# Two attention layers on 64 small images: values of two head triples in one matmul, keys spread on ScalarE, projections cut in equal halves

## The diff under test

The two halves of a chunk share one value matmul: 96 weight columns (values of both halves) and 72 columns, into rows 0 to 95, of which ScalarE copies the two diagonal blocks, rows 0 to 95 of the second half first, and then rows 0 to 47 of the first half over it. Output weights and z lose their padding to 128 rows. First keys are spread by three ScalarE passes, key by key, right out of PSUM into a ring of 3 x 576 columns for each chunk; VectorE's pass is gone. Each layer's projection is cut into two of 288 columns (q with half of v, k with the other half), in adjacent banks that are read together. Gathers are six DMAs in place of three. Second-layer weights land in the z rings and not in the first layer's staging buffer, so their loads do not wait for it. Banks are assigned anew and the order lists of all engines are new; the lists are left out of the diff. The second scores keep VectorE's spread of the keys.

```diff
     R = w_lora.shape[0]
     RANK = R // E
     G = R + E
+    EVEN = D + D // 2
...
-        o1_w = sb("o1_w", [P, CH, D])
+        o1_w = sb("o1_w", [C, CH, D])
         w2_high = sb("w2_high", [P, 3, G + 3 * D], fp32r)
         w2_low = sb("w2_low", [P, G + 3 * D], fp32r)
         lora_high = sb("lora_high", [R, 3 * D], fp32r)
         lora_low = sb("lora_low", [R, 3 * D], fp32r)
-        o2_w = sb("o2_w", [P, CH, D])
+        o2_w = sb("o2_w", [C, CH, D])
         proj_b = sb("proj_b", [P, D])
         ident = sb("ident", [P, P])
...
         v1 = sbs("v1", [P, HH, PB], n=NW)
         v1x = sbs("v1x", [KEYS, 3, HH * PB], n=NV)
-        k1T = sb("k1T", [C, CH, QRING])
+        k1T = sb("k1T", [C, CH, QRING, HH])
         q1 = sb("q1", [C, CH, 2, QRING])
-        k1 = sbs("k1", [C, CH, 3, KEYS])
         pat = sbs("pat", [KEYS, CP * 3, S])
...
         z2T = sb("z2T", [P, CH, ZRING])
+
...
-        ps_xnT = banks[1][:, 0:2 * P]
-        ps_qk1 = banks[6][:, 0:2 * D]
-        ps_v1 = banks[5][:, 0:D]
+        psum = ctx.enter_context(nc.psum_tensor("psum", [P, 8, 512], fp32))
+        banks = [psum[:, i, :] for i in range(8)]
+        ps_tok = banks[4][:, 0:D]
+        ps_xnT = banks[5][:, 0:2 * P]
+
+        ps_in1 = [banks[2][:, 0:EVEN], banks[3][:, 0:EVEN]]
+        ps_1 = psum[:, 2:3 + 1, 0:EVEN]
+        ps_qk1 = ps_1[:, :, 0:D].rearrange("t b (h d) -> t b h d", d=DH)
+        ps_v1 = ps_1[:, :, D:EVEN]
         ps_t1 = banks[5][0:C, 0:4 * P]
-        ps_s1 = banks[3]
+        ps_s1 = banks[6]
         ps_z1 = banks[7]
-        ps_y1 = banks[1][:, 0:D]
-        ps_x2T = banks[7][:, 0:2 * P]
+        ps_y1 = banks[3][:, 0:D]
+        ps_x2T = banks[2][:, 0:2 * P]
         ps_gate = banks[0][:, 0:G]
-        ps_cat = banks[2][:, 0:2 * P]
-        ps_qk2 = banks[4][:, 0:2 * D]
-        ps_t2 = banks[1][0:C, 0:4 * P]
-        ps_v2 = banks[0][:, G:G + D]
-        ps_s2 = banks[7]
-        ps_sa = banks[3]
-        ps_pT = banks[2]
-        ps_z2 = banks[5]
-        ps_y2 = banks[6][:, 0:D]
+        ps_cat = banks[6][:, 0:2 * P]
+        ps_in2 = [banks[0][:, G:G + EVEN], banks[1][:, G:G + EVEN]]
+        ps_2 = psum[:, 0:1 + 1, G:G + EVEN]
+        ps_qk2 = ps_2[:, :, 0:D]
+        ps_v2 = ps_2[:, :, D:EVEN]
+        ps_t2 = banks[4][0:C, 0:4 * P]
+        ps_s2 = banks[5]
+        ps_sa = banks[7]
+        ps_pT = banks[6]
+        ps_z2 = banks[3]
+        ps_y2 = banks[2][:, 0:D]
 
         x_in = [sem(f"x_in{i}") for i in range(NX)]
...
-                    c = slice(h * PB, (h + 1) * PB)
-                    sp.dma_start(v1x[g % NV][h * S:(h + 1) * S, 0:n // S, c],
+                for h, f in itertools.product(range(HH), range(2)):
+                    c = slice((f * HH + h) * 2 * DH, (f * HH + h + 1) * 2 * DH)
+                    sp.dma_start(v1x[g % NV][h:KEYS:HH, 0:n // S, c],
                                  v1_rows[first:first + n, c].rearrange("(i j) e -> j i e", j=S))\
                         .then_inc(v1_spread[g % NV], 16)
 
...
+                for i in range(2):
+                    sp.dma_start(w2_in[i], w_qkv2[i]).then_inc(qkv2_in, 16)
+                sp.dma_start(w2_in[2][D2:WITH_ONE, :], w_qkv2_rest).then_inc(qkv2_in, 16)
+
+            def load_lora():
+                sp.dma_start(lora_in, w_lora).then_inc(lora_in_set, 16)
 
             def load_last():
                 sp.dma_start(o2_w[:, :, :], w_o2).then_inc(last_in, 16)
...
-            def project_qk1(t):
-                after(own_set, "qk1")
-                after(other_set, "qk1")
-                after(out_set, "o2")
-                issued["qk1"] += 1
+            def project1(b, t):
                 if t == 0:
                     pe.wait_ge(w1_set, 2)
                     pe.wait_ge(w1_first_set, 1)
                     pe.wait_ge(w1_cast[2], 2)
                 pe.wait_ge(x1l_set, t + 1)
-                c = slice(0, 2 * D)
+                c = slice(b * EVEN, (b + 1) * EVEN)
                 x, low = x1h[t % NB], x1l[t % NB]
-                nc.tensor.matmul(ps_qk1, x[:, 0, :], w1_high[:, 0, c], start=True, stop=False)
-                nc.tensor.matmul(ps_qk1, x[:, 0, :], w1_low[:, c], start=False, stop=False)
-                nc.tensor.matmul(ps_qk1, low[:, 0, :], w1_high[:, 0, c], start=False, stop=False)
-                nc.tensor.matmul(ps_qk1, x[:, 1, :], w1_high[:, 1, c], start=False, stop=False)
-                nc.tensor.matmul(ps_qk1, low[0:ONES, 1, :], w1_high[0:ONES, 2, c],
-                                 start=False, stop=True).then_inc(qk1_done, 1)
-
-            def project_v1(t):
-                after(v1_copied, "v1")
+                dst = ps_in1[b]
+                nc.tensor.matmul(dst, x[:, 0, :], w1_high[:, 0, c], start=True, stop=False)
+                nc.tensor.matmul(dst, x[:, 0, :], w1_low[:, c], start=False, stop=False)
+                nc.tensor.matmul(dst, low[:, 0, :], w1_high[:, 0, c], start=False, stop=False)
+                nc.tensor.matmul(dst, x[:, 1, :], w1_high[:, 1, c], start=False, stop=False)
+                return nc.tensor.matmul(dst, low[0:ONES, 1, :], w1_high[0:ONES, 2, c], start=False, stop=True)
+
+            def project_q1(t):
+                after(own_set, "qk1")
+                after(other_set, "qk1")
+                after(h1_set, "o1")
+                after(z2_copied, "z2")
+                issued["qk1"] += 1
+                project1(1, t).then_inc(qk1_done, 1)
+
+            def project_k1(t):
+                after(own_set, "v1")
+                after(other_set, "v1")
+                after(x2l_set, "x2T")
+                after(out_set, "o2")
+                issued["v1"] += 1
+                project1(1 - 1, t).then_inc(v1_done, 1)
+
+            def turn_qk1(t):
+                after(x1l_set, "xnT")
                 after(q1_set, "t1")
...
             def scores1(g):
                 after(square_set, "s1")
-                after(shifted, "sa")
+                after(hwl_set, "cat")
+                after(prob_set, "pT")
                 issued["s1"] += 1
                 pe.wait_ge(q1_set, (span(g)[0] + span(g)[1] - 1) // P + 1)
-                pe.wait_ge(k1_set, g + 1)
+                pe.wait_ge(k1T_set, (span(g)[0] + span(g)[1] - 1) // P + 1)
                 dst = grouped(ps_s1, g)
                 for c in range(CH):
                     for i in range(GROUPS[g][1]):
                         at = (span(g)[0] + i * S) % QRING
-                        mm = nc.tensor.matmul(dst[:, c, :, i * S:(i + 1) * S], k1[g % NB][:, c, i, :],
+                        mm = nc.tensor.matmul(dst[:, c, :, i * S:(i + 1) * S], k1T[:, c, at:at + S, :].rearrange("r k h -> r (k h)"),
                                               q1[:, c, :, at:at + S], start=True, stop=True)
                 mm.then_inc(s1_done, 1)
 
             def values1(g):
                 after(z1_copied, "z1")
-                after(x2l_set, "x2T")
-                after(s2_copied, "s2")
+                after(shifted, "sa")
                 issued["z1"] += 1
-                pe.wait_ge(v1_spread[g % NV], 16 * HH * (g // NV + 1))
+                pe.wait_ge(v1_spread[g % NV], 16 * 2 * HH * (g // NV + 1))
                 pe.wait_ge(pat_set, g + 1)
                 n = GROUPS[g][1]
+
+                dst = ps_z1[0:C, 0:CP * n * S].rearrange("p (c f t) -> p c f t", c=CH, f=2)
                 for i in range(n):
+                    v = v1x[g % NV][:, i, :].rearrange("k (e c) -> k c e", c=CH)
                     for c in range(CH):
-                        for half in range(2):
-                            cp = c * 2 + half
-                            mm = nc.tensor.matmul(
-                                ps_z1[half * PB:half * PB + HH * DH, (c * n + i) * S:(c * n + i + 1) * S],
-                                v1x[g % NV][:, i, cp::CP], pat[g % NB][:, cp * n + i, :], start=True, stop=True)
+                        mm = nc.tensor.matmul(dst[:, c, :, i * S:(i + 1) * S], v[:, c, :],
+                                              pat[g % NB][:, 2 * c * n + i:2 * c * n + n + i + 1:n, :], start=True, stop=True)
                 mm.then_inc(z1_done, 1)
 
...
                     pe.wait_ge(o1_in, 16)
                 pe.wait_ge(z1_copied, group_of(P * t + P - 1) + 1)
                 at = P * t % ZRING
                 for c in range(CH):
-                    mm = nc.tensor.matmul(ps_y1, z1T[:, c, at:at + P], o1_w[:, c, :],
+                    mm = nc.tensor.matmul(ps_y1, z1T[0:C, c, at:at + P], o1_w[:, c, :],
                                           start=(c == 0), stop=(c == CH - 1))
                 mm.then_inc(y1_done, 1)
 
             def turn_x2(t):
...
                 after(v2_copied, "gate")
+                after(qk2_copied, "gate")
                 issued["gate"] += 1
                 if t == 0:
-                    pe.wait_ge(w2_set, 3)
+                    pe.wait_ge(w2_set, 2)
+                    pe.wait_ge(w2_rest_set, 1)
                 pe.wait_ge(x2l_set, t + 1)
```

(185 more changed lines are left out.)

535 lines of the change are left out of this document (236 added, 299 removed).

## The computation

```python
h = patches(x) @ W.T + b                                  # 2304 x 768 -> 2304 x 192
# first attention, on layernorm(h)
q, k = rope(rmsnorm(q, g)), rope(rmsnorm(k, g))           # per head of 16
pattern = square(q @ k.T / 16) * causal
h = h + (pattern @ v) @ Wo.T
# second attention, on layernorm(h)
probs = softmax(x @ Wg.T + bg); top 2 of 8 experts -> combine
delta = (x @ A.T + ba) * combine @ Bm + combine @ bb      # rank 16 per expert
qkv = x @ Wqkv.T + bqkv + 2 * delta
attn = softmax(q @ k.T / 4)
h = h + (attn @ v) @ Wproj.T + bproj
```

## Where the time went without the edit

| what | before |
|---|---|
| time, median of 3 | 315.22 us |
| profiled execution: its own time, and its span | 315.1 us, 313.1 us |
| TensorE busy (2810 instructions) | 294.1 us, 94% |
| TensorE weight loads, overlapping | 276.8 us |
| VectorE busy | 240.1 us, 77% |
| ScalarE busy | 154.6 us, 49% |
| GpSimd busy | 161.8 us, 52% |
| spread of the first keys (VectorE, 36 of 3 images' keys and 8 of smaller pieces) | 20.2 us |
| copy of the first keys out of PSUM (ScalarE, 128 x 2 columns) | 0.372 us each |
| copy of a group of z out of PSUM (ScalarE, 216 columns) | 0.340 us each |
| packets of DMA, of these under 512 B | 28559, 17197 |

### One profiled run, no edit

How to read it: one execution, slowest core, us unless ns; L and a number is a source line. 1 busy time by engine, 2 the same in 40 slices (tenths; PEclk the granted TensorE clock), 3 DMA queues, 4 the chain that set the end, 5 groups by cost and what they waited for, 6 DMA issues and landing times.

```text
span 313.1 us, 8234 instructions
## 1 busy us (share of the span) xinstructions
PE 294.1 (94%) x2810; PEld 276.8 (88%) x2810; DVE 240.1 (77%) x839; ACT 154.6 (49%) x447; POOL 161.8 (52%) x131
## 2 busy tenths in 40 slices
PE   4696989989999999999999989999999999999996
PEld 4596979879999999998999989899999999999984
DVE  3475899999978769695689986978878885588772
ACT  1312645435566645445154557553637546556651
POOL 5158586866842554655363668328654632321151
PEclk9977999999999999999999999999999999999999
DMA  6556300503421003132030110201100310011011
GB/s 188 209 156 185 109 25 17 158 14 87 146 79 36 26 1 89 22 102 68 20 86 27 33 50 3 71 28 33 39 21 5 84 52 28 25 36 46 15 53 40
DMA packets 28559, 19.66 MB, mean 63 GB/s; under 512 B 17197, under 2 KB 25645, under 8 KB 28520
## 3 DMA queue, kind: packets, MB, share of 16 engines
q1 hardware_dynamic: 27392, 18.41, 20.1%
q10 hardware_dynamic: 1128, 0.74, 0.9%
HBM read 13.82 MB, written 5.31 MB: 61 GB/s over the span
## 4 chain that ended last, share of the span: by engine, by line
PE 66%; DVE 16%; POOL 6%; DMA 6%; issue 4%; ACT 1%; ACTq 1%; SPq 0%; DVEq 0%; POOLq 0%
PE bank L363 12%; PE bank L632 7%; PE bank L476 6%; PE bank L382 6%; PE bank L460 6%; PE bank L593 5%; PE bank L647 3%; DMA rope<-in_rope_rows 3%; POOL rms L1298 3%; PE bank L492 3%; DMA x_sb<-in_x_tiles 2%; DVE k L1023 2%; DVE qkr L1013 1%; PE bank L553 1%; POOL rstd L1277 1%
## 5 line engine op out<-in xcount | busy, mean ns | idle before, releaser
L1298 POOL TENSOR_TENSOR rms<-ms,minus_half 128x24 f32<-128x24 f32 x18 | 76.7, 4262 | 15.1 <-DVE ms L981 15.0
L382 PE MATMUL bank<-tok_w,x_sb 128*128 128x192 f32 x216 | 45.0, 365 | 8.0 <-DMA x_sb<-in_x_tiles 8.0
L382 PEld LDWEIGHTS bank<-tok_w,x_sb 128*128 128x128 f32 x216 | 40.6, 216 | 9.0 <-DMA x_sb<-in_x_tiles 4.3
L1312 POOL TENSOR_TENSOR en<-en,rden 108x432 f32<-108x432 f32 (+1 forms) x22 | 22.1, 1005 | 44.4 <-DVE rden L1153 44.4
L1306 POOL TENSOR_TENSOR pat<-pat,keep 108x432 f32<-108x432 f32 (+1 forms) x22 | 25.3, 1151 | 19.8 <-ACT pat L774 19.8
L460 PE MATMUL bank<-q,k 96*108 96x72 f32 x256 | 28.1, 259 | 1.0 <-DVE k L1023 1.0
L460 PEld LDWEIGHTS bank<-q,k 96*108 96x108 f32 x256 | 26.3, 175 | 2.4 <-issue 2.1
L476 PEld LDWEIGHTS bank<-pat,v1x 108*48 108x48 f32 x512 | 24.8, 185 | 3.7 <-issue 2.5
L632 PEld LDWEIGHTS bank<-prob,v2x 108*48 108x48 f32 x512 | 24.9, 185 | 3.4 <-issue 2.5
L593 PE MATMUL bank<-q,k 96*108 96x72 f32 x256 | 27.6, 257 | 0.0
L632 PE MATMUL bank<-prob,v2x 108*48 108x36 f32 x512 | 27.3, 259 | 0.1
(11 more groups left out here) (158 smaller groups left out, 786.8 us busy)
## 6 DMA issues: line engine op xcount, KB each, us to landing
x_sb<-in_x_tiles SPq DMA_DIRECT2D x17, 384.0 KB, 4.0
v_rows<-v SPq DMA_DIRECT2D x36, 96.0 KB, 1.6
out_h<-out_all SPq DMA_DIRECT2D x18, 96.0 KB, 1.7
v1x<-v_rows SPq DMA_DIRECT2D x60, 27.0 KB
v2x<-v_rows SPq DMA_DIRECT2D x60, 27.0 KB
w_in<-in_w_qkv SPq DMA_DIRECT2D x2, 356.0 KB
tok_w<-in_w_tok SPq DMA_DIRECT2D x3, 192.0 KB, 3.3
w_in<-in_w_qkv SPq DMA_DIRECT2D x2, 288.0 KB, 8.3
```

Of the source, the lines that this page charges most:

```text
L382: mm = nc.tensor.matmul(ps_tok, x_sb[t % NX][:, c, :], tok_w[:, c, :], start=(c == 0), stop=(c == CK - 1))
L1298: nc.gpsimd.tensor_tensor(rms[t % NB][:, :], ms[t % NB][:, :], minus_half[:, :], ALU.pow)\
L1312: nc.gpsimd.tensor_tensor(en[g % NB][0:n, :, :], en[g % NB][0:n, :, :], rden[g % NB][0:n, :].unsqueeze(2).broadcast_to([n, H, S]), ALU.mult)\
```

## Forecast, written ahead of the run

The prediction took TensorE to bound the kernel, busy for 294.13 of 313.10 us. From 315.2 us it took off 10 saved on TensorE and added 2.5 of losses, about 307.5 us, range 300 to 316.

## Timing with the edit

Change in run time: +2.4%.

The changed kernel takes 321.81 us (median of 4 runs, 319.34 to 324.12), against 314.80 us for the kernel before in the same comparison (314.31 to 315.40). The ratio is 1.0236, with a 95% interval of 1.0184 to 1.0288: it is slower by 7 us, where 307.5 us was forecast. The profiled execution took 319.34 us, its span is 317.5 us.

The account below looks back on a forecast made before the run.

Parts of the forecast that it names:

- TensorE is the limit, and its work shrinks by about 10 us: Whole kernel: only shortening TensorE's own stream helps; values (4.4 to 9 us) and projections (3 to 5 us) save about 10 us.
- Values of a group: TensorE's value matmuls for three images: 1.21 us becomes 1.00 to 1.11, over 44 groups 4.4 to 9 us less.
- a pair of projection matmuls: TensorE's projections: a pair falls from 0.30 to 0.27 us, nine pairs in each of 18 tiles, 3 to 5 us saved.
- The forecast's 0.13 for 192 columns: TensorE's projections: 192-column records start 0.13 us apart, set by a fixed cost; 288 columns should take 0.13 to 0.14.
- ScalarE reaches 185 us and stays off the limit: ScalarE: added key passes and z copies, roughly 16 and 14 us, make 185 of 305 us, below TensorE.
- The key pass: ScalarE's spread of first keys: two more passes of about 0.4 us for 20 pieces, roughly 16 us.
- The second z copy: ScalarE's added copy for each z group: 0.3 us each, roughly 14 us in all.
- Gathers in twice as many, half as long pieces: Value gathers: their cost was counted within the 2 to 3 us taken back, with no size of its own.
- 2 to 3 us of losses: Allowance for z copies two dependent steps before output projections, shared banks and the gathers; 2.5 us in the sum.
- The way to the other side: Shared banks and longer ScalarE queue idle TensorE 0.8 us more per tile, 14 us, giving 319 us; chance of slower 0.18.

## Review

### Why the prediction was wrong

**The main cause.** The kernel became slower (321.8 us, against 314.8 before) because SyncE, which issues every gather of values one after another, sent them too late for TensorE. The change made six gather DMAs of each three, and spread those of the first layer over every third partition, which doubled the issue of one from 0.38 to 0.76 us. Issuing gathers took 150 us of SyncE and not 50; value matmuls then waited in five places, 6.4 us in all, where none had waited for a gather before, and in two places the granted clock was low after such waits. With the partitions adjacent again and all else as changed the kernel took 309.3 us, with three DMAs in place of six 309.7 us, and with both 310.0 us. These three time the gathers alone; their values do not stand where the value matmuls expect them. The old kernel with only these gathers took 328.2 us, where 314.3 us was its time without them.

**TensorE is the limit, and its work shrinks by about 10 us: right.** Values of a group went from 1.21 to 1.07 us, and a pair of projection matmuls of 384 and 192 columns (0.17 + 0.13) became two of 288 at 0.13 each. The forecast's 0.13 for 192 columns was an average that held the slow first step (0.19 us); the later ones are 0.11 us apart, so a pair went from about 0.29 to 0.27 us, and the first record of a group saved more. The sum came out all the same. With cheap gathers TensorE was busy for 283.3 us against 294.1, 10.8 us less.

**ScalarE reaches 185 us and stays off the limit: right in sum.** It was busy for 183.8 us. The key pass was mis-sized: it took 0.594 us in place of the 0.4 assumed. The profile before had the query pass of the same size, with the same kind of mask, at 0.471 us; that it writes adjacent elements, and the key pass every third one, is the likely rest, not tried by itself. The second z copy took 0.33.

**"Gathers in twice as many, half as long pieces" inside 2 to 3 us of losses: the step that failed.** The change sends values in six gather DMAs for a group in place of three. They were priced, together with the longer chains on ScalarE, as a small delay and not as time of the engine that issues them. The count could be priced from the profile before (132 issues of 0.38 us are 50 us, so twice that is 100), and 100 turned out to be harmless: the kernel with six DMAs into adjacent partitions ran in 309.3 us. What tipped it was the doubled issue time of a strided destination, which no row of the kernel before showed. With it the cost was 12 us (321.8 against 309.3).

**The way to the other side: near in size by luck, wrong in mechanism.** The forecast's strongest way to a slower kernel gave 319 us, from shared banks and ScalarE's longer queue. These stay in place in all three kernels with cheaper gathers, which ran at 309 to 310 us.

**The clock was left out.** Between the changed kernel and the one with both gather edits the spans differ by 9.8 us (317.5 and 307.7). 4.5 us of it is idle time of TensorE (28.9 and 24.4), and 5.3 us is busy time (288.6 and 283.3) for the same instructions. The clock accounts for most of the busy time: the changed kernel ran below full clock from 56 to 64 and from 262 to 270 us, right at late gathers, and the other kernel did not. One minus the clock, times TensorE's busy time, summed over those windows, is 4.5 us, an estimate. The mean clock of a whole run says less: with three DMAs in place of six it was 0.976, nearly the 0.973 of the changed kernel, but TensorE was busy for only 283.7 us, as much of its low clock fell at the end, where TensorE had little to do (0.54 in the last 8.6 us, 4.52 of them busy). Nor does every late gather lower the clock: after the longest, 2.22 us, it stayed full. The Trainium skill, "TensorE: Matmul & The Clock Gate", Part 1, says that the throttled state is the default and activity releases it. The traces agree: in the kernel before with the new gathers TensorE waited 5.34 us, and the eight microseconds in which that wait ended had a mean clock of 0.57.

**What stays open.** With adjacent partitions and three DMAs 309.97 us was measured where 307.5 us was forecast. The idle time of TensorE is 24.4 us against 19.0 before, so 5.4 us came back and not 2.5. Of it 2.7 us lie after 270 us and 1.3 us between 40 and 100 us. Waits for normalized tokens (4.3 us, before 2.0), rotated queries and keys (1.3, before 0.4) and copies of z (1.2, before 0.5) are longer; whether ScalarE's queue, the bank plan or the new order lists do it was not tried. Nor was it tried why a strided destination takes twice the time to issue.

### What to carry to other kernels

Count a DMA twice: what it takes to land, and what its issue takes of the queue that sends it. Add up issue times per engine as for any other engine, and look at them anew when a layout for the matmul (here keys by token and then by head) changes partitions or piece sizes at the far end of a transfer. When a kernel whose limit is TensorE loses time though TensorE's work fell, compare waits and granted clock before looking at the arithmetic: each late operand costs its wait, and may cost more at the lower clock (here 6.4 us of waits and about 4.5 us of clock).

### What the runs showed of the hardware

- Issue of a gather DMA of 36 partitions on SyncE: 0.38 us with adjacent partitions, with three pieces of 128 bytes or of 256 bytes per partition, and 0.76 us with every third partition, also with either size. The price went with the partition step and not with the bytes. The time from the last issue to landing hardly changed (medians of 1.25 to 1.45 us for first-layer groups in all six kernels).
- The Trainium skill, "DMA: Bandwidth & Descriptors", "Issuing engines are not separate DMA queues", says that the sequencer's time to initiate a DMA is usually small relative to the DMA. Here one issue took 0.76 us, and landing followed 1.45 us after the last of a group (median); the six issues of a group took 4.8 us. The issue was not small, and the measurement decides for this case.
- SyncE could be loaded with 100 us of gather issues without a measurable loss against 50 (309.3 and 310.0 us), and the kernel lost 12 us at 150. The cost is not proportional. SyncE still waited 106 us in all at 150, so it was not full; values were late where gathers came one behind another in its queue.
- ScalarE's masked pass of 96 x 256 over keys, which writes every third element, took 0.594 us; the masked pass of that size over queries, which writes adjacent elements, took 0.471 us.
- The time of one kernel often moves with its granted clock from run to run: the kernel with adjacent partitions took 306.1 us at 0.995 and 310.1 us at 0.983. It is no strict order: the changed kernel took 322.0 us at 0.954 and 324.1 us at 0.959.
